# Attention with a softmax shift: the shift is turned by VectorE and carried through memory instead of being turned by TensorE; suffix sums within their own group, loads in two halves

## The edit

- VectorE turns the shift, in a fourth step behind the three that make it (`MAX_STEPS` 4). It turns blocks of 32x32, so a block of 32 queries is left on its own 32 partitions; four DMAs store the blocks to memory (`shift_d`), SyncE waits for them, and four DMAs load the rows into `q_op`. TensorE's transposes, ScalarE's copies and their places in the ring of score banks are gone.
- The suffix sums of quarter u are made at step 2 of unit u of their own group, one per unit, in the first and the last group too. `after` has two buffers.
- `load_scores` loads the first 1024 columns of q and k at the start of the group in front, and the others behind the load of values; the waits follow the halves. The same bytes go in twice as many DMAs.

```diff
--- before.py
+++ after.py
@@ -49,13 +49,11 @@
 TOKEN_STEPS = 12
 PIECES_FROM = TOKEN_STEPS + 8
 PIECES_UNTIL = B * NCH * TOKEN_STEPS - 2
-TOKEN_SHIFT_AT = {(6, 0): 0, (6, 6): 1}
-
-
-SHIFT_AT = {(3, 3): 0, (3, 10): 1, (1, 2): 2, (2, 8): 3}
-SV_AT = {(3, 2): 0, (3, 4): 1, (3, 7): 2, (3, 9): 3}
-FIRST_SV_AT = {(0, 0): 0, (0, 1): 1, (0, 2): 2, (0, 3): 3}
-MAX_STEPS = 3
+
+
+WEIGHT_AT = {(3, 3): 0, (3, 10): 1, (1, 2): 2, (2, 8): 3}
+SV_AT = {(0, 2): 0, (1, 2): 1, (2, 2): 2, (3, 2): 3}
+MAX_STEPS = 4
 NORM_STEPS = 4
 LAG = 2
 NORM_AT = GH * LAG + 1
...
@@ -207,7 +201,7 @@
         self.q_op = sb("q_op", [P, 2, GH // 2, T], F32R)
         self.k_op = sb("k_op", [P, 2, GH // 2, T], F32R)
         self.v_sb = sb("v_sb", [P, 2, NT, GH * HW])
-        self.after = sb("after", [P, NT, GH, HD])
+        self.after = sb("after", [P, 2, NT, GH, HD])
         self.v_after = sb("v_after", [P, 2, NT, GH * HW])
         self.keys_after = sb("keys_after", [P, P])
         self.ones = sb("ones", [P, P])
...
@@ -272,15 +267,17 @@
             rows = self.k_op[e * HALF + ROWS:e * HALF + KROWS].rearrange("r p j (n w) -> r (p j n) w", w=P).bitcast(F32)
             sp.dma_start(rows, self.ones[0:SHIFT_PARTS].unsqueeze(1).broadcast_to([SHIFT_PARTS, GH * NT, P])).then_inc(self.ones_placed, 16)
 
-    def load_scores(self, sp, i, p):
-
+    def load_scores(self, sp, i, p, half):
+
+        cols = slice(half * (T // 2), (half + 1) * (T // 2))
+        loaded = (self.front_loaded, self.back_loaded)[half][p]
         for r in range(len(Q_PARTS)):
             for e in range(2):
                 rows = slice(e * HALF + r * HD, e * HALF + (r + 1) * HD)
-                sp.dma_start(self.q_op[rows, p].bitcast(F32),
-                             self.parts_in[Q_PARTS[r], 0, i, p, e]).then_inc(self.q_loaded[p], 16)
-                sp.dma_start(self.k_op[rows, p].bitcast(F32),
-                             self.parts_in[K_PARTS[r], 1, i, p, e]).then_inc(self.k_loaded[p], 16)
+                sp.dma_start(self.q_op[rows, p, :, cols].bitcast(F32),
+                             self.parts_in[Q_PARTS[r], 0, i, p, e][:, :, cols]).then_inc(loaded, 16)
+                sp.dma_start(self.k_op[rows, p, :, cols].bitcast(F32),
+                             self.parts_in[K_PARTS[r], 1, i, p, e][:, :, cols]).then_inc(loaded, 16)
 
     def load_chunk(self, sp, c):
 
@@ -295,16 +292,21 @@
 
     def loaded(self, p, groups):
 
-        return (groups - (p == 0)) * self.LOADS
+        return (groups - (p == 0)) * 2 * self.LOADS
 
     def place_shift(self, sp, p, u, n):
 
         sp.wait_ge(self.shift_t_ready, n + 1)
+        sp.wait_ge(self.shift_loaded[u % 2], (n // 2 + 1) * self.SHIFTS)
+        by_block = self.shift_d[u % 2].rearrange("r e j (s b w) -> b s (r e j) w", s=SUB, w=HW)
+        for b in range(P // HW):
+            sp.dma_start(by_block[b], self.shift_t[b * HW:(b + 1) * HW, u % 2]).then_inc(self.shift_stored, 16)
+        sp.wait_ge(self.shift_stored, (n + 1) * (P // HW) * 16)
         for part in range(SHIFT_PARTS):
             for e in range(2):
-                row, at = e * HALF + ROWS + part, part * GH + e * 2
+                row = e * HALF + ROWS + part
                 sp.dma_start(self.q_op[row:row + 1, p, :, u * CH:(u + 1) * CH].bitcast(F32),
-                             self.shift_t[at:at + 2, u % 2]).then_inc(self.shift_loaded[u % 2], 16)
+                             self.shift_d[u % 2, part, e].unsqueeze(0)).then_inc(self.shift_loaded[u % 2], 16)
 
     def load_values(self, sp, i, p):
 
...
@@ -361,6 +363,11 @@
             dve.wait_ge(self.hi_ready, n + 1)
             dve.scalar_tensor_tensor(by_head[1], self.row_max[:, u], -1.0, by_head[0], ALU.mult,
                                      ALU.subtract).then_inc(self.shift_ready, 1)
+        if k == 3:
+            dve.wait_ge(self.shift_ready, n + 1)
+            if n >= 2:
+                dve.wait_ge(self.shift_stored, (n - 1) * (P // HW) * 16)
+            dve.transpose(self.shift_t[:, u % 2], self.shift[:, u].rearrange("p s r h -> p (s r h)")).then_inc(self.shift_t_ready, 1)
 
     def after_piece(self, dve, f, n0, base, close):
 
...
@@ -733,17 +731,6 @@
                         last = pe.matmul(psum[:, s], lhs[:, cc, t * P:(t + 1) * P], weights[:, cc],
                                          start=(cc == 0), stop=(cc == CC - 1))
                 return last
-
-            piece_behind_turn = {pieces_beside_tokens(*at).stop: u for at, u in TOKEN_SHIFT_AT.items()}
-
-            def turn_shift(u, pieces_before):
-
-                pe.wait_ge(ops.shift_ready, u + 1)
-                pe.wait_ge(ops.piece_reduced, pieces_before + MRING)
-                for s in range(SUB):
-                    last = pe.transpose(ps_m[0:SHIFT_PARTS * GH, 0, s * P:(s + 1) * P],
-                                        ops.shift[:, u, s].rearrange("p r h -> p (r h)"), ident[:])
-                last.then_inc(ops.shift_turned, 1)
 
             def batch(b, last_batch):
                 def pieces(c, step):
...
@@ -893,7 +875,7 @@
 
                     if not first:
                         sp.wait_ge(scores_ready, (i * 2 + p) * SLOTS)
-                    ops.load_scores(sp, i + p, 1 - p)
+                    ops.load_scores(sp, i + p, 1 - p, 0)
                 if not first:
                     keep_normed(i - 1 + p, 1 - p, NCH - 1)
                 ops.place_shift(sp, p, 2, unit_of(i, p, 2))
@@ -902,6 +884,7 @@
                     sp.wait_ge(masked_done, unit_of(i, p, 0) + 1)
                     sp.wait_ge(probs_used, weighed_to(unit_of(i, p, 0)))
                     ops.load_values(sp, i + p, 1 - p)
+                    ops.load_scores(sp, i + p, 1 - p, 1)
                 keep_normed(i, p, 0)
                 keep_normed(i, p, 1)
                 ops.place_shift(sp, p, 3, unit_of(i, p, 3))
@@ -962,7 +945,6 @@
                 for u in range(NCH):
                     if u == 2 and not last:
 
-                        pool.wait_ge(v_after_ready, G * 4 + 4)
                         ops.add_up_after(pool, 1 - p, G + 1, i + 1 + p)
                     if last and u == 1:
                         pool.wait_ge(masked_done, unit_of(i, p, 0) + 1)
@@ -1011,13 +993,6 @@
                 act.copy(v_after[:, p, quad * SUB:(quad + 1) * SUB].rearrange("p s (h w) -> p (s h) w", w=HW)[:, :, 0:HD],
                          ps_s[:, bank, 0:SUB * GH * HD].rearrange("p (f d) -> p f d", d=HD)).then_inc(v_after_ready, 1)
 
-            def keep_shift(u, n, earlier, bank):
-
-
-                act.wait_ge(shift_turned, n + 1)
-                act.wait_ge(shift_loaded[u % 2], (earlier + 1) * SHIFTS)
-                act.copy(shift_t[:, u % 2], ps_s[0:SHIFT_PARTS * GH, bank]).then_inc(shift_t_ready, 1)
-
             def keep_sums(n, par):
 
                 act.wait_ge(masked_done, n + 2)
@@ -1037,20 +1012,13 @@
                             slot = (KT0[u] + kt) * GH + h
                             act.wait_ge(scores_ready, G * SLOTS + slot + 1)
                             act.activation(probs[:, slot % PRING, 0:width],
-                                           ps_s[:, bank_of("scores", slot, first, last), 0:width], ACT.Exp).then_inc(probs_ready, 1)
+                                           ps_s[:, bank_of("scores", slot, i * 2 + p), 0:width], ACT.Exp).then_inc(probs_ready, 1)
                             if h != GH // 2 - 1:
                                 continue
-                            if first and (u, kt) in FIRST_SV_AT:
-                                keep_suffix(0, FIRST_SV_AT[u, kt], FIRST_SV_AT[u, kt],
-                                            bank_of("own suffix", FIRST_SV_AT[u, kt], first, last))
-                            if (u, kt) in SV_AT and not last:
-                                keep_suffix(1 - p, SV_AT[u, kt], (G + 1) * 4 + SV_AT[u, kt],
-                                            bank_of("suffix", SV_AT[u, kt], first, last))
-                            if (u, kt) in SHIFT_AT and not (nxt and last):
-                                v = SHIFT_AT[u, kt]
-                                weight(unit_of(i, p, v + nxt), v)
-                                keep_shift(v, unit_of(i, p, v + nxt), (G + (nxt > 0)) * (NCH // 2) + v // 2,
-                                           bank_of("shift", v, first, last))
+                            if (u, kt) in SV_AT:
+                                keep_suffix(p, SV_AT[u, kt], G * 4 + SV_AT[u, kt], bank_of("suffix", SV_AT[u, kt], G))
+                            if (u, kt) in WEIGHT_AT and not (nxt and last):
+                                weight(unit_of(i, p, WEIGHT_AT[u, kt] + nxt), WEIGHT_AT[u, kt])
                         if kt == LAG - 1 and not (first and u == 0):
                             keep_sums(unit_of(i, p, u - 1), (u - 1) % 2)
                 if last:
...
@@ -1162,7 +1117,7 @@
                 values = v_sb[:, p, tiles].rearrange("p s (h w) -> p (s h) w", w=HW)[:, :, 0:HD]
                 width = SUB * GH * HD
```

(69 more changed lines are left out.)

7 lines of the change are left out of this document (removed).

## What the kernel has to compute

```python
x = layernorm(x)                                  # xn: [2, 2048, 256]
qkv = xn @ w_in.T                                 # 16 heads of 16
att = einsum('bhqd,bhkd->bhqk', q, k) / 4
att = where(causal, att, 0.0)                     # masked scores are 0, not -inf
att = softmax(att)
attn = (att @ v) @ w_out.T
ffn = sigmoid(xr @ W_r.T) * (relu(xk @ W_k.T)**2 @ W_v.T)   # xr, xk: xn mixed with its previous token
out = x_in + attn + ffn
```

## The kernel as it stood

| | before |
|---|---|
| median of 3 runs | 1134.02 us (1129.29 to 1135.19) |
| profiled execution, its own time | 1134.35 us |
| its span | 1132.6 us |
| granted TensorE clock, mean | 0.983 |
| TensorE busy | 1080.0 us (95%) |
| VectorE busy | 842.5 us (74%) |
| ScalarE busy | 713.4 us (63%) |
| GpSimd busy | 385.8 us (34%) |
| chain that ended last | TensorE 75%, VectorE 13%, ScalarE 4%, issue 4%, DMA 2% |

### Profiler output for the unedited kernel

How to read it: one execution, slowest core, us unless ns; L and a number is a source line. 1 busy time by engine, 2 the same in 40 slices (tenths; PEclk the granted TensorE clock), 3 DMA queues, 4 the chain that set the end, 5 groups by cost and what they waited for, 6 DMA issues and landing times.

```text
span 1132.6 us, 21906 instructions
## 1 busy us (share of the span) xinstructions
PE 1080.0 (95%) x8192; PEld 542.6 (48%) x8192; DVE 842.5 (74%) x1153; ACT 713.4 (63%) x1519; POOL 385.8 (34%) x945
## 2 busy tenths in 40 slices
PE   5999998999999999999989999999999989999998
PEld 3665554544444444444435444444444434444445
DVE  5567787678879787987867878878887878789213
ACT  2433333267776677777757776777777657767672
POOL 3211121354414341444224424442532433244301
PEclk9999999999999899999969999999999989999999
DMA  3585744392019000900280019002800460002033
GB/s 127 174 271 177 214 149 149 131 117 62 2 20 122 30 3 17 124 31 7 37 119 11 6 22 140 8 7 38 124 6 6 58 104 7 6 2 86 25 98 117
DMA packets 53390, 83.61 MB, mean 74 GB/s; under 512 B 6308, under 2 KB 36260, under 8 KB 49572
## 3 DMA queue, kind: packets, MB, share of 16 engines
q1 hardware_dynamic: 52132, 78.01, 32.9%
q0 software_dynamic: 1152, 4.19, 1.2%
HBM read 43.78 MB, written 33.55 MB: 68 GB/s over the span
## 4 chain that ended last, share of the span: by engine, by line
PE 75%; DVE 13%; ACT 4%; issue 4%; DMA 2%; POOL 0%; SPq 0%; ACTq 0%; DVEq 0%; POOLq 0%
PE ps_o L1189 22%; PE ps_s L1175 21%; DVE part_max L347 10%; PE ps_m L330 7%; PE ps_vr L733 4%; ACT probs L1039 4%; PE ps_qk L724 4%; PE ps_m L1220 3%; PE ps_o L1200 2%; PE ps_m L337 2%; PE ps_xt L782 2%; PE ps_qk L733 2%; PE ps_s L1164 2%; DMA x_in<-x 1%; PE ps_pieces L330 1%
## 5 line engine op out<-in xcount | busy, mean ns | idle before, releaser
L1039 ACT ACTIVATE probs<-ps_s 128x512 f32<-128x512 f32 (+3 forms) x1280 | 599.6, 536 | 249.6 <-PE ps_s L1175 241.5
L347 DVE TENSOR_REDUCE part_max<-ps_m 128x2 f32<-128x1024 f32 (+2 forms) x594 | 616.6, 1059 | 152.7 <-PE ps_m L330 115.1
L1175 PE MATMUL ps_s<-q_op,k_op 50*128 50x512 f32 (+3 forms) x1280 | 447.9, 429 | 10.0 <-ACT probs L1039 5.2
L330 PE MATMUL ps_m<-k_op,q_op 48*128 48x512 f32 (+3 forms) x1188 | 355.3, 419 | 16.6 <-DVE part_max L347 9.4
L1175 PEld LDWEIGHTS ps_s<-q_op,k_op 50*128 50x128 f32 x1280 | 210.7, 188 | 313.1 <-ACT probs L1039 214.2
L984 POOL TENSOR_SCALAR_AFFINE_SELECT probs<-probs 128x128 f32<-128x128 f32 x512 | 145.0, 292 | 485.7 <-ACT probs L1039 477.2
L1189 PE MATMUL ps_o<-probs,v_sb 128*32 128x512 f32 (+3 forms) x2560 | 307.9, 551 | 2.2 <-issue 2.2
L330 PEld LDWEIGHTS ps_m<-k_op,q_op 48*128 48x128 f32 x1188 | 169.3, 189 | 43.8 <-DVE part_max L347 33.8
L950 POOL TENSOR_TENSOR diag_weight<-ident,masked_weight 128x256 f32<-128x256 f32 x256 | 150.5, 623 | 40.7 <-ACT masked_weight L1005 40.7
L337 PE MATMUL ps_m<-mask,pick 64*128 64x64 bf16 (+1 forms) x932 | 96.5, 210 | 0.0
L1189 PEld LDWEIGHTS ps_o<-probs,v_sb 128*32 128x32 f32 x2560 | 51.1, 108 | 76.7 <-issue 38.1
(11 more groups left out here) (81 smaller groups left out, 715.9 us busy)
## 6 DMA issues: line engine op xcount, KB each, us to landing
parts_d<-parts SPq DMA_DIRECT2D x32, 512.0 KB, 4.7
q_op<-parts_d SPq DMA_DIRECT2D x42, 256.0 KB, 13.9
k_op<-parts_d SPq DMA_DIRECT2D x42, 256.0 KB, 16.2
vpad_d<-v_pad SPq DMA_DIRECT2D x32, 256.0 KB, 3.3
v_sb<-vpad_d SPq DMA_DIRECT2D x8, 1024.0 KB, 12.4
x_in<-x SPq DMA_DIRECT2D x8, 512.0 KB, 5.2
ffn_d<-ffn SPq DMA_DIRECT2D x8, 512.0 KB, 3.2
attn_t<-normed SPq DMA_DIRECT2D x128, 32.0 KB, 2.0
```

What stands on the lines that cost most here:

```text
L330: last = pe.matmul(ps_m[:, f % ring * 2 + e, 0:width], self.q_op[rows, p, j, q0:q0 + P], self.k_op[rows, p, j, pc * CH:pc * CH + width], s ...
L347: dve.tensor_reduce(both, ps_m[:, bank:bank + 2, 0:width], AX_X, ALU.max).then_inc(self.piece_reduced, 1)
L1039: act.activation(probs[:, slot % PRING, 0:width], ps_s[:, bank_of("scores", slot, first, last), 0:width], ACT.Exp).then_inc(probs_ready, 1)
L1175: pe.matmul(ps_s[:, bank_of("scores", slot, first, last), 0:CH - q0], k_op[rows, p, h % 2, kt * P:(kt + 1) * P], q_op[rows, p, h % 2, u * ...
```

## Forecast, written ahead of the run

TensorE was taken as the limit almost everywhere in attention. 1134 us less 20 for the turns gives 1114; 3 us back for waits on VectorE and 1 us for token-stage stores give 1118 us, range 1107 to 1130.

## Measured

The edit saved 3.0% of the run time.

| | before | after |
|---|---|---|
| median | 1133.93 us (1129.29 to 1135.19, 4 runs) | 1099.01 us (1091.09 to 1104.94, 4 runs) |
| ratio | | 0.9695 (0.9621 to 0.9769) |
| span and granted clock of the profiled execution | 1132.6 us, 0.983 | 1092.7 us, 0.992 |
| TensorE at half clock, by the trace's clock record | 40.1 us | 21.6 us |

The change made the kernel 34.9 us faster, 3.1%; forecast were 16 us and a time of 1107 to 1130. The four runs after differ mostly by their clock: 1091.09 us at a mean of 0.997, 1095.51 at 0.992, 1102.52 at 0.986, 1104.94 at 0.983.

A forecast was written before the change was run, and what follows sets the result against it.

The forecast's parts named there:

- The turn off TensorE: Attention and beside the tokens: removing the shift turns, 18.9 and 1.2 us, comes off the time nearly whole, 20 us.
- VectorE's turns: VectorE gains 32 small turns of the shift, estimated at 0.2 us each, 6 us.
- TensorE's waits for VectorE: Before the pieces: VectorE's load rises while TensorE wants its pieces sooner; 3 us given back on waits of 9.4 us.
- The halved loads move the same bytes: Loads of q and k: halving them moves the same bytes; no term in the sum.
- The strongest way to the other side: Shift rows of unit 2 or 3 late behind loads; TensorE waits 3 us in 12 of 32 units, 1154 us; thought unlikely.
- The suffix sums "only move": Suffix sums in attention: 32 before and after, only moved; no term in the sum.
- The end of the token stage: Stores there cost 1 us, as the queue stands still for the detour of a shift through memory.

## Review

### Why the prediction missed, step by step

**The turn off TensorE: right in direction and mechanism, and near in size.** It was forecast that taking TensorE's transposes of the shift out would bring their busy time, 20 us, nearly whole. With halved loads on both sides and the suffix sums in front on both, the kernel took 1116.91 us with the turns on TensorE and 1096.12 us with them on VectorE: 20.8 us. An undisturbed group fell from 107.7 to 105.7 us, which makes some 16 us for eight groups, somewhat less than the 18.9 us of the turns there; attention started 4.3 us earlier in the profiled executions (229.1 to 224.8 us), which was not forecast. So the match with 20 us is in part luck. VectorE's turns were estimated at 6 us and took 6.5. TensorE's waits for VectorE were to grow by 3 us and grew from 9.4 to 12.6, but not for the reason given, the turns as a load on VectorE: with the turns moved and nothing else they were 9.8 us, with the loads halved and nothing else 12.0, and with both 11.0.

**"The halved loads move the same bytes": the step that failed.** They were priced at nothing. The kernel before with halved loads alone took 1116.91 us against 1130.41, 13.5 us less. The changed kernel with whole loads took 1129.63 us, its whole gain gone. A whole load of q and k for the next group puts 3.1 MB in the queues at once, and two things come late beside it: TensorE's own instructions, and, with the turn moved, the shift. In the kernel before it is the instructions: blocks that came 494 to 512 instructions behind the last left TensorE still for 0.9 to 3.0 us in four of the groups, each time at a block's end, and behind the three longer stops it ran at half clock for 6.8 to 20.5 us. Together these groups were 21.9 us longer than undisturbed ones in the profiled execution. Whether the shorter DMAs or the later second half removed these stops was tried only in the changed kernel, not in this one. The trace of the kernel before had shown them: TensorE's waits for "issue" of 8.1 us, three of them over 1 us, all within the first 30 us of a group, and a granted clock of 0.983. The prediction did not weigh them. Their sum is under 1% of the span; but a stop of 3.0 us cost its group 9.7 us.

**The main cause of the outcome** is two parts of the change. The shorter load queue brings 13.5 us alone, and the turn off TensorE brings 20.8 us on top of it. Together, with the suffix sums still in the group in front, they are 34.3 us (1130.41 to 1096.12); the whole change measured 34.9. The second part needs the first: with whole loads the turn costs 11 us instead. For the same reason the halved loads are worth more than 13.5 us, some 30, in a kernel whose shift takes the detour.

**The strongest way to the other side: the mechanism was real, its condition was missed.** It was feared that the shift's rows would come late behind the loads of operands, at 3 us in 12 units. With the detour and whole loads, exactly this happened: stores issued by 695.0 us had landed only at 704.2, TensorE waited up to 4.2 us at the start of unit 2 in four groups, in three more TensorE waited for its instructions, and the kernel took 1141.57 us, 11 us more than before. It stayed away only because the same change halved the loads: in the changed kernel the stores of the shift of unit 2 are issued from 668.2 to 670.8 us, and the row loads follow at 672.0, before the values and the second half are issued. The timeline of SyncE's issues in the changed kernel:

```profile
665.66 2.47 SPq L866 DMA_DIRECT2D attn_t<-normed  x4
668.23 2.61 SPq L303 DMA_DIRECT2D shift_d<-shift_t  x4
671.98 2.34 SPq L308 DMA_DIRECT2D q_op<-shift_d  x4
674.42 0.34 SPq L313 DMA_DIRECT2D v_sb<-vpad_d  x1
```

It is the place of the second half, behind the values, that counts most. With both halves issued together, as many and as short DMAs took 1119.16 us, between the 1099.01 of halves apart and the 1129.63 of whole loads: some 20 to 26 us come from the queue's length and 7 to 10 from the shorter DMAs.

**The suffix sums "only move": right in the sum, but by luck, as two effects nearly cancel.** With the sums back in the group in front the changed kernel took 1096.12 us, the same within the spread. In the middle groups their new place saves 0.7 us each (105.7 to 105.0 us). In the first group it leaves TensorE idle for 1.1 us at the start of attention, and 17 us at half clock follow; with the first group's sums put back into that gap the clock stays full there, and the kernel took 1089.52 us, a gain that the intervals (0.9605 to 0.9708 against 0.9621 to 0.9769 of the kernel before) do not settle.

**The end of the token stage** was to cost 1 us for the detour. Attention started at 223.8 us instead of 227.7, so the stage gained instead: no turn sits between its pieces, and TensorE no longer waits 2.7 us there for ScalarE's copy of the shift. All kernels here with the turn on VectorE started attention at 223.4 to 225.7 us, those with it on TensorE at 227.7 and 229.1; which of the two reasons it is was not tried alone.

The page Runtime: NRT & Kernel Launch of the Trainium skill, section Instruction fetch mechanics, says that an engine's instructions are refilled in blocks of 16 KiB, 256 instructions, by the sequencer's own DMA queue. The traces agree: blocks of 16,384 bytes, one per about 256 of TensorE's records. It also gives TensorE a buffer of 128 KiB, or 2048 instructions, and calls the refill mostly hidden. Here the measurement decides: in the three kernels with whole loads TensorE stood still for 0.9 to 3.7 us in all ten cases in which a block came 483 to 528 instructions behind the last, and in none with 479 or less, waits for a shift aside. All ten stops begin 193 instructions above a multiple of 256 and end 1.5 to 2.0 us after the late block has landed, and no other stop of attention over 0.8 us begins there. So TensorE had run out of instructions with one block late, which looks like a reserve of two blocks, some 512 instructions, and not of eight. The page TensorE: Matmul & The Clock Gate of the Trainium skill, section Part 1: The HAM clock gate (the "warmup" mystery), says that an idle TensorE falls from 2.4 to 1.2 GHz. In attention the traces mostly agree, by a granted clock of 0.50 behind, or still within, 24 of the 25 stops of 1.1 to 4.2 us; in the token stage none of the nine stops of 1.1 to 1.9 us brought it.

What stays open: which short stop brings half clock, and how long it lasts, from 3.4 to 23.9 us, followed no rule seen here, and in the runs with all sums in front and with the first group's sums early the clock also fell once in the last group (for 6.8 and 13.7 us) with no stop over 0.6 us before it. The granted clock goes with most of the spread between runs of one kernel.

### What to carry to other kernels

Before a bulk load is issued, ask what will stand behind it in the queues: small transfers that are waited for soon, and the engines' own instructions. Put the part that is not needed yet behind them, rather than only cutting the load into pieces. And read a few waits for "issue" together with the granted clock just behind them: with a TensorE that is busy for 95% of the time, two stops of about 3 us made their groups 5.8 and 9.7 us longer. When work is taken from a gap in TensorE's stream, look at what filled the gap.

### What the runs showed of the hardware

- TensorE stopped for 0.9 to 3.7 us in all ten cases in which a block of its instructions (16 KiB, one per 256) came 483 to 528 instructions behind the last, beside a 3.1 MB load (in the kernel before at a DMA share of 1.0, 115 to 120 GB/s). All ten stops begin at the same place within a block.
- Four stores of 4 KB had landed 9 us after the last issue behind such a load (695.0 to 704.2 us), against 1.2 us at most without it (670.8 to 672.0).
- The granted clock fell to 0.50 within or behind all 15 stops of 2.2 to 4.2 us and nine of the ten of 1.1 to 1.8 us in attention, for 3.4 to 23.9 us, but behind none of nine stops of 1.1 to 1.9 us in the token stage. A matmul of 512 columns took 0.79 instead of 0.50 us at it.
